# Turning attention's probabilities with VectorE and transfers instead of TensorE, and normalising after the sum

### What does this kernel compute?

```python
s = jnp.einsum('bhqd,bhkd->bhqk', q, k) * scale          # causal mask in branches 1 and 3
a = jnp.einsum('bhqk,bhkd->bhqd', softmax(s), v)
out = (g[:, 0] * a1 + g[:, 1] * a2 + g[:, 2] * a3) @ w_proj
...
fs = routing(softmax(xt @ Wr + br))                       # 4096 tokens x 64 experts, most entries zero
h = silu(xt @ Wup + bup) * (xt @ Wgate + bgate) * fs[:, :, None]
out = jnp.einsum('teh,ehd->td', h, Wdown) + fs @ bdown
```

### Which lines change?

The probabilities stay unnormalised. VectorE transposes each unit within blocks of 32 x 32, two units behind its maximum (`flip`), and 16 transfers per query tile put the blocks in place (`move`). The values of a query tile are summed per branch in PSUM; reciprocals, repeated over the value columns, are transposed by TensorE (`spread_rec`), copied by ScalarE (`rec_out`), multiplied by VectorE (`scale`) and added by GpSimd (`add_branches`) to branch 2, which has a bank of its own. Units of the two wider query tiles get their maxima one branch at a time. The rotary products go to GpSimd. Expert factors are written to DRAM and read back, each expert's row repeated over its 32 hidden units (`spread`). The router's work on a batch moves one group later.

```diff
+            def move(it, qt):                      # SyncE
+                sp.wait_ge(flipped.sem, flipped.at(it, (qt + 1) * HPG))
+                for i in range(P // SQ):
+                    for j in range(P // SQ):
+                        sp.dma_start(turned_tile(qt)[j * SQ:(j + 1) * SQ, i], flipped_tile(qt)[i * SQ:(i + 1) * SQ, j])\
+                            .then_inc(moved[qt].sem, 16)
...
+            def spread(jj, n):
+                half, m = divmod(n, HT)
+                sp.wait_ge(h_ready.sem, h_ready.at(jj, n + 1 - FRING))
+                rows = f_dram[half, m * EPT:(m + 1) * EPT, bass.ds(jj * T, T)]
+                sp.dma_start(f_slot(n), rows.unsqueeze(1).to_broadcast([EPT, HID, T]))\
+                    .then_inc(f_back[n % FRING].sem, 16)
...
-            def normalise(it, u):                  # GpSimd
-                pool.wait_ge(rec_ready.sem, rec_ready.at(it, u + 1))
-                p = probs(u)
-                pool.tensor_tensor(p, p, rec[:, u % 2].unsqueeze(2).to_broadcast([P, 2, span(u)]), ALU.mult)\
-                    .then_inc(normed.sem, 1)
+            def rope(src, cosine, sine, a, b_):    # as it was on VectorE
+                H = ROPE // 2
+                pool.tensor_tensor(a, src, cosine, ALU.mult)
+                pool.tensor_tensor(b_[..., 0:H], src[..., H:ROPE], sine[..., 0:H], ALU.mult)
+                return pool.tensor_tensor(b_[..., H:ROPE], src[..., 0:H], sine[..., H:ROPE], ALU.mult)
...
+            def add_branches(it, par, qt):
+                rows = attT[:, par, qt * P:(qt + 1) * P]
+                pool.wait_ge(selv_ready.sem, selv_ready.at(it, 1))
+                pool.wait_ge(scaled.sem, scaled.at(it, qt + 1))
+                pool.tensor_tensor(rows, rows, scaledT[:, 0], ALU.add).then_inc(half_added.sem, 1)
+                pool.wait_ge(half_added.sem, half_added.at(it, qt + 1))
+                pool.tensor_tensor(rows, rows, scaledT[:, 1], ALU.add).then_inc(att_ready.sem, 1)
...
-            def turn(it, u, start=False):          # TensorE
...
-                for a in range(2):
-                    for kb in range(u // HPG + 1):
-                        mm = pe.transpose(turn_tiles(u)[:, a, tile(kb)], probs(u)[:, a, tile(kb)], ident)
-                mm.then_inc(turned.sem, 1)
+            def spread_rec(it, qt):
+                pe.wait_ge(rec_ready.sem, rec_ready.at(it, qt + 1))
...
+                for a in range(2):
+                    mm = pe.transpose(values(qt)[:, (2 + a) * P:(3 + a) * P],
+                                      rec[:, a].rearrange("p h c -> p (h c)"), ident)
+                mm.then_inc(rec_spread.sem, 1)
...
             def weigh_values(it, g, qt):
-                pe.wait_ge(pT_ready.sem, pT_ready.at(it, (qt + 1) * HPG))
+                pe.wait_ge(moved[qt].sem, moved[qt].at(it, moved[qt].per))
                 pe.wait_ge(act_v1.sem, act_v1.at(it, 1))
+                pe.wait_ge(rec_back.sem, rec_back.at(it, qt + 1))
...
                     if u % HPG == 2:
-                        if u >= 6:
-                            weigh_values(it, g, (u - 6) // HPG)
+                        if u >= 10:
+                            weigh_values(it, g, (u - 10) // HPG)
                         elif not start:
-                            weigh_values(it - 1, g + 1, TT - 1)
+                            weigh_values(it - 1, (g - 1) % NG, (u + 6) // HPG)
...
-                mm = pe.matmul(bank(4 + s), selw[0:3 * SORT, m], fsel[:, half, m * EPT // SORT],
-                               start=True, stop=True)
-                mm.then_inc(pe_f.sem, 1)
...
+            def one_over(it, qt):                  # VectorE
...
+                for a in range(2):
+                    ins = dve.reciprocal(rec[:, a], den[:, qt % 2, :, a].unsqueeze(2).to_broadcast([P, HPG, VD]))
+                ins.then_inc(rec_ready.sem, 1)
+            def scale(it, qt):
+                dve.wait_ge(rec_back.sem, rec_back.at(it, qt + 1))
+                dve.wait_ge(summed.sem, summed.at(it, qt + 1))
+                both = scaledT[:].rearrange("p a c -> p (a c)")
+                dve.tensor_tensor(both, both, values(qt)[:, 0:2 * P], ALU.mult)\
+                    .then_inc(scaled.sem, 1)
-                dve.tensor_copy(turned_tile(qt)[:, h, :, 0:span(u)], turn_tiles(u))\
-                    .then_inc(pT_ready.sem, 1)
+            def flip(it, u, first=False):
...
+                dve.transpose(flipped_tile(qt)[:, :, h * n:(h + 1) * n],
+                              probs(u).rearrange("p a (k j r) -> p j (a k) r", j=P // SQ, r=SQ))\
+                    .then_inc(flipped.sem, 1)
```

More of the change, by code:

```diff
@@ L43 @@
 EPT = P // HID
-SORT = 32
+FRING = 4
+SQ = 32
 NBLK = B // 2
@@ L216, in probs, with piece, values @@
                 return probx[:]
-            return prob[:, u % 3 if u < 3 else (u - 4) % 3, :, 0:span(u)]
+            slot = u % 3 if u < 3 else (u - 4) % 3
+            return prob[:, slot].rearrange("p a c -> p (a c)")[:, 0:2 * span(u)].rearrange("p (a c) -> p a c", a=2)
+        def piece(u, a):
+            return u if u < NARROW else NARROW + 2 * (u - NARROW) + a
+        def values(qt):
+            return bank(4 if qt % 2 else 6)
         def score_tiles(u):
@@ L378, in keep_runs, with batch_moves @@
                 sp.dma_start(sorted_dram[tb], runs[1][:]).then_inc(runs_kept.sem, 16)
-            with sp.Fori(1, B - 1) as b:
[L381 to L390, removed]
-            sp.wait_ge(spilled.sem, 16 * (B - 1))
-            sp.dma_start(x2nT[:, 0:(B - 1) * T].rearrange("p (b c) -> p b c", c=T),
-                         x2dram[0:B - 1].rearrange("b p c -> p b c")).then_inc(ld_e.sem, 16)
-            keep_runs(B - 2)
+            sp.sem_inc(runs_kept.sem, runs_kept.base)
+            sp.sem_inc(score_kept.sem, score_kept.base)
+            for g in range(NG):
+                for qt in range(TT):
+                    move(g, qt)
+            def batch_moves(b, last):
+                for g in range(NG):
+                    if last and g == NG - 1:
+                        sp.wait_ge(act_t2.sem, act_t2.at(B * NG - 1, 1))
+                        for dst, src in loads_experts:
+                            sp.dma_start(dst, src).then_inc(ld_e.sem, 16)
+                    for qt in range(TT):
+                        move(b * NG + g, qt)
+                        if g == 0 and qt == 3:
+                            spill(b - 1)
+                        if g == 1 and qt == 1:
+                            keep_scores(b - 1)
+                keep_runs(b - 1)
+            with sp.Fori(1, B - 1) as b:
+                batch_moves(b, False)
+            batch_moves(B - 1, True)
+            sp.wait_ge(spilled.sem, 16 * (B - 1))
+            sp.wait_ge(moved[TT - 1].sem, moved[TT - 1].at(B * NG, 0))
+            x2_of = x2nT.rearrange("p (b c) -> p b c", c=T)
+            for first, end, loaded in ((0, 1, ld_x2), (NBLK, NBLK + 1, ld_x2), (1, NBLK, ld_x2_others),
+                                       (NBLK + 1, B - 1, ld_x2_others)):
+                sp.dma_start(x2_of[:, first:end], x2dram[first:end].rearrange("b p c -> p b c"))\
+                    .then_inc(loaded.sem, 16)
             sp.wait_ge(score_kept.sem, 16 * (B - 1) + score_kept.base)
@@ L424, in block_of @@
[L424 to L436, removed]
@@ L437, in _, with keep_y @@
-            block_of(NBLK - 1, True)
+            def spread(jj, n):
[4 more added lines that the diff above has]
+                    .then_inc(f_back[n % FRING].sem, 16)
+            def keep_y(jj, half):
+                sp.wait_ge(y_ready.sem, y_ready.at(jj, half + 1))
+                sp.dma_start(out.rearrange("(b t p) c -> b p t c", t=TT, p=P)[half * NBLK + jj],
+                             yout[half][:]).then_inc(stored.sem, 16)
@@ new lines, in _ @@
+            f_rows = f_dram.rearrange("h e c -> (h e) c")
+            sp.wait_ge(routed_ready.sem, 1)
+            sp.dma_start(f_rows[:, 0:T], routed[:, 0:T]).then_inc(f_kept.sem, 16)
+            sp.wait_ge(f_kept.sem, 16)
+            spread(0, 0)
+            spread(0, 1)
+            sp.wait_ge(routed_ready.sem, 2)
+            sp.dma_start(f_rows[:, T:HALF], routed[:, T:HALF]).then_inc(f_kept.sem, 16)
+            for n in range(2, 2 * HT):
+                spread(0, n)
+                if n == HT + 5:
+                    keep_y(0, 0)
@@ L438, in _ @@
+            sp.wait_ge(f_kept.sem, 32)
+            with sp.Fori(1, NBLK) as jj:
+                for n in range(2 * HT):
+                    spread(jj, n)
+                    if n == 5:
+                        keep_y(jj - 1, 1)
+                    if n == HT + 5:
+                        keep_y(jj, 0)
+            keep_y(NBLK - 1, 1)
             sp.wait_ge(stored.sem, 16 * B + stored.base)
@@ L482, in group @@
                 for u in range(NU):
[L483 to L486, removed]
+                    if u in (3, 7) and not (first and g == 0):
+                        add_branches(it - 1, (g - 1) % 2, u // HPG + 2)
```

(115 more changed lines are left out.)

362 lines of the change are left out of this document (170 added, 192 removed).

### Where does the old version spend its time?

How to read it: one execution, slowest core, us unless ns; L and a number is a source line. 1 busy time by engine, 2 the same in 40 slices (tenths; PEclk the granted TensorE clock), 3 DMA queues, 4 the chain that set the end, 5 groups by cost and what they waited for, 6 DMA issues and landing times. The chain is left out here.

```text
span 2395.2 us, 48585 instructions
## 1 busy us (share of the span) xinstructions
PE 2188.5 (91%) x16176; PEld 1471.6 (61%) x16176; DVE 1938.0 (81%) x4182; ACT 1105.3 (46%) x3105; POOL 903.1 (38%) x753
## 2 busy tenths in 40 slices
PE   5899999989999999999999999999999889179999
PEld 3566666656666666666666666666666544147666
DVE  4478778987998899789978987899888779877776
ACT  2455555545554555455545555555555477000000
POOL 1354444444544444445444444454444400000000
PEclk9899999999999999999999999999999999579999
DMA  4000000000000000000000000000000278035443
GB/s 107 1 2 2 1 6 4 2 4 6 4 2 5 8 2 1 5 8 2 1 4 8 2 2 4 8 2 2 4 8 1 87 272 305 25 109 143 138 136 95
DMA packets 54421, 91.21 MB, mean 38 GB/s; under 512 B 8416, under 2 KB 15328, under 8 KB 53920
## 3 DMA queue, kind: packets, MB, share of 16 engines
q1 hardware_dynamic: 35744, 54.52, 6.9%
q10 hardware_dynamic: 18432, 33.56, 4.8%
HBM read 47.17 MB, written 39.32 MB: 36 GB/s over the span
## 5 line engine op out<-in xcount | busy, mean ns | idle before, releaser
L448 POOL TENSOR_TENSOR prob<-prob,rec 128x768 f32<-128x768 f32 (+3 forms) x480 | 621.3, 1295 | 550.9 <-DVE rec L1489 550.8
L654 ACT ACTIVATE prob<-banks,nmax 128x384 f32<-128x384 f32 (+3 forms) x960 | 506.6, 534 | 429.3 <-DVE nmax L1480 427.7
L1480 DVE TENSOR_REDUCE nmax<-banks 128x2 f32<-128x768 f32 (+3 forms) x512 | 417.2, 815 | 101.2 <-PE banks L961 99.4
L975 PEld LDWEIGHTS banks<-cst,prob 128*128 128x128 f32 x2496 | 287.9, 143 | 185.1 <-issue 108.4
L975 PE MATMUL banks<-cst,prob 128*128 128x128 f32 x2496 | 362.6, 278 | 37.6 <-DVE pTe L1499 16.9
L959 PE MATMUL banks<-k3T,qT 128*128 128x128 f32 (+3 forms) x1024 | 390.0, 463 | 0.0
L959 PE MATMUL banks<-k1T,qT 128*128 128x128 f32 (+3 forms) x1024 | 373.2, 446 | 16.9 <-issue 16.7
L1499 DVE COPY pTo<-banks 128x512 f32<-128x512 f32 (+1 forms) x256 | 243.4, 951 | 73.6 <-PE banks L975 72.1
L454 POOL TENSOR_TENSOR qk<-ra,rb 128x512 f32<-128x512 f32 x128 | 173.8, 1358 | 276.9 <-DVE rb L1365 276.9
L961 PE MATMUL banks<-maskb,identb 128*128 128x128 bf16 x1024 | 225.1, 220 | 0.0
L959 PEld LDWEIGHTS banks<-k3T,qT 128*128 128x128 f32 x1024 | 155.7, 192 | 87.9 <-issue 71.2
(11 more groups left out here) (260 smaller groups left out, 3483.5 us busy)
## 6 DMA issues: line engine op xcount, KB each, us to landing
silu_dram<-pTo SPq DMA_DIRECT2D x128, 256.0 KB, 2.1
pTo<-silu_dram ACTq DMA_DIRECT2D x128, 256.0 KB, 2.6
x2dram<-attT SPq DMA_DIRECT2D x7, 256.0 KB, 2.0
x2nT<-x2dram SPq DMA_DIRECT2D x1, 1792.0 KB, 15.2
prob<-prob SPq DMA_DIRECT2D x48, 32.0 KB, 1.9
wide<-in_w_up SPq DMA_DIRECT2D x1, 1024.0 KB, 5.0
wide<-in_w_gt SPq DMA_DIRECT2D x1, 1024.0 KB, 7.3
out_x<-xn SPq DMA_DIRECT2D x4, 256.0 KB, 4.0
```

The source lines that it names most:

```text
L448: pool.tensor_tensor(p, p, rec[:, u % 2].unsqueeze(2).to_broadcast([P, 2, span(u)]), ALU.mult)\
L654: ins = act.activation(probs(u)[:, a], score_tiles(u)[:, a], ACT.Exp, bias=nmax[:, u % 2, a:a + 1], accum_out=den[:, u % 2, a:a + 1])
L975: mm = pe.transpose(turn_tiles(u)[:, a, tile(kb)], probs(u)[:, a, tile(kb)], ident)
L1480: dve.tensor_reduce(nmax[:, u % 2], score_tiles(u), AX.X, ALU.max, negate=True).then_inc(maxed.sem, 1)
```

### What were the times without the change?

| | before |
|---|---|
| time, median of 3 | 2396.2 us (2393.89 to 2401.06) |
| profiled execution | 2397.41 us, span 2395.2 us |
| TensorE busy | 2188.5 us (91%) |
| VectorE busy | 1938.0 us (81%) |
| ScalarE busy | 1105.3 us (46%) |
| GpSimd busy | 903.1 us (38%) |
| moved by transfers | 91.21 MB |
| granted TensorE clock, mean | 0.966 |

### What did the forecast say?

TensorE was taken to set the pace in attention and the expert stage. Attention 1650 us, 15 at its end, routing 160 and experts 250 gave about 2080 us, 8 in 10 between 2010 and 2220.

### Faster or slower?

New time over old: 1.116, so slower.

The change makes the kernel slower: 2675.8 us (median of 4 runs, 2671.33 to 2682.26) against 2397.9 us before, a ratio of 1.116 with a 95% interval of 1.113 to 1.119. The forecast was 2080 us, between 2010 and 2220. The profiled execution after has a span of 2669.5 us, 274 us more than before.

The account below looks back on a forecast made before the run.

Parts of the forecast that it names:

- the transfer share of the expert stage: Expert stage: factors' transfers double the share from 0.44 to about 0.88 of the old 276 us, giving 250 us.
- broadcast reciprocals, scalings and split maxima: Attention, VectorE: new work of about 170 us, besides 418 us of flips.
- forecast gain of about 250 us in attention: Attention: forecast to end at 1665 us, where the kernel before ended it at 1917 us.
- at the old 93%: Attention: TensorE's busy time falls from 1827 to 1489 us; at an unchanged busy share this takes 1600 us.
- almost a second bound: Attention: VectorE's work sums to near 1450 us, 90% of the 1600 us set by TensorE.
- 50 us were added for waits: Attention: waits on nearly full VectorE and on GpSimd's rotary tiles raise 1600 us to 1650 us.
- The way to a slower kernel that the forecast named: Attention: a flip takes VectorE twice a copy's time, VectorE needs 1870 us, kernel ends near 2430 us; slower 0.12.
- The price of a flip: Attention, VectorE: flips move as many elements as the copies did, so they were estimated at 418 us.
- the block transfers cause no stall of weight: Attention: 64 transfers more per group, 22 us of issues in some 51 us; no steady-state stall, 15 us at the end.
- the forecast pace: Attention: TensorE busy 1489 us within 1600 us, before 50 us of waits.

### Why was the prediction wrong?

The kernel became 278 us slower, and it stands 596 us above the forecast. By stages of the profiled execution, attention is 359 us above its forecast, the expert stage 217 and the routing 18. The two causes named first account for 250 of the 278 us; the third paragraph is about the gain in attention that was counted on.

**The main cause of the slowdown is the shape of the expert factors' transfers.** The forecast doubled the transfer share of the expert stage from 0.44 to 0.88 of the old 276 us, and so came to 250 us. This takes all 16 engines for granted. The transfer reads 4 expert rows, each repeated 32 times, with the 4 outermost. The stage took 467 us (298 before) at a share of 0.45, with VectorE waiting 247 us for factors: a stream that holds everything back while the engines look half empty. Exactly four packets were in flight 49% of the time, and fewer almost never. With the same bytes laid out as 32 x 4 rows the stage took 290 us at a share of 0.89, and the kernel 2502.2 us in place of 2675.8, 173.6 less. So the term's size was about right for a spread stream (250 forecast, 290 measured with it spread), and the step that failed was to read the mean share of 16 engines as room on each of them. The Trainium skill, page "DMA: Bandwidth & Descriptors", section "Why a DMA increments its semaphore by 16 and not by 1", says that a transfer runs on the largest number of engines up to 16 that divides the slowest dimension of both sides; that is 4 for 4 x 32 rows and 16 for 32 x 4. The traces agree with that, with 0.45 and four packets in flight against 0.89 and sixteen; which engine a packet ran on stands in no row.

**The second cause is the reciprocals.** The forecast put the broadcast reciprocals, scalings and split maxima at 170 us together. They measured 288: the reciprocals 224.7, the scalings 49, and the maxima 15 more than before. A reciprocal took 918 ns for 128 elements where 2 elements had taken 158 ns: 760 ns for 126 more elements, 6.0 ns each, against 1.05 ns in the copies (683 ns for 512 elements, 1219 ns for 1024). Taking each reciprocal once and copying it 32 times cut VectorE's rows by 134 us and the kernel to 2598.4 us. The Trainium skill, page "VectorE: DVE Perf Modes", section "Walkthrough: the 8-slice pipeline in each mode", says that a reciprocal is an iterative division, repeated 8 times; the trace agrees in kind, at 6.0 ns an element.

**The forecast gain of about 250 us in attention never came, and the step that failed is "at the old 93%".** The forecast took TensorE's busy time in attention, subtracted 375 us of transposes, added 37, and kept its busy share; VectorE at 90% of that time was "almost a second bound", and 50 us were added for waits. The busy time itself fell by less: up to the end of attention from 1791 to 1669 us, 122 us and not 338. Busy time times granted clock (0.98 before, 0.90 after) gives an estimate of the work at full clock, 1755 and 1502 us. By it three quarters of the subtraction, 253 us, took place, and the lower clock gave back about half of that. (Rows of matmuls overlap. Before, those of this stage add to 2309 us for a busy time of 1791, so subtracting whole rows takes off too much.)

And the busy share fell from 93% to 82%, because a mean over the stage hides that a group has two halves with different limits. Over 24 groups, 6.7 us of the transposes lay in the half with the wide query tiles and 5.1 us in the other. In the wide half VectorE was already busy 25.1 of 28.7 us, and the change raised that to 29.9 of 32.1. Its flips cost what the copies had cost (7.3 against 7.6 us); the reciprocals rose from 1.3 to 3.5 us, the sorting passes, of which the changed schedule puts 29 of 45 into wide halves (17 before), from 3.8 to 5.4, and the scalings brought 0.5. The forecast had no term for the moved sorting. Of the 7.4 us of rotary products that VectorE lost in a group, 6.1 had stood in the narrow half, where TensorE was the limit at 97%. So TensorE was relieved most where VectorE took over, and VectorE was relieved where it mattered less. How much less, two runs that spared VectorE work show: taking the reciprocals once, and leaving most sorting passes out, gave back 0.92 and 0.84 us of time for each us of VectorE in the wide halves, but 0.42 and 0.55 in the narrow ones. In one wide half without its passes, 4.6 us less on VectorE made it 3.8 us shorter, from 29.0 to 25.2, with as many matmuls on TensorE.

**What was not the cause.** The transfers of the flipped blocks: with a quarter of the issues TensorE's waits for them left the list, and the kernel took 2653.2 us, 22.6 less. The waits at the group boundary as such: with 34 useless transposes per group in them the clock rose from 0.90 to 0.93 over attention and the kernel took 2678.1 us, no change. The way to a slower kernel that the forecast named, a flip at twice the price of a copy, did not happen (967 against 951 ns).

**What was right.** The price of a flip, and that the block transfers cause no stall of weight.

**What stays open.** With the factor transfers spread and the reciprocals taken once, both together, the kernel takes 2425.8 us, 1.2% above the kernel before, and the halves with the wide query tiles still have VectorE busy 28.1 of 30.4 us. That the rest lies in the placing of VectorE's work between the halves is read from the windows and from the run with most sorting passes left out; moving the same work from the wide halves to the narrow ones was not tried. The price of the lower clock stays open as well. In a narrow half TensorE is busy 27.6 us at a clock of 0.91, which by the same estimate is 25.2 us of work at full clock, so up to some 2.4 us a group may hang on it (four kernels with clocks of 0.91 to 0.95 there all come to 25.1 to 25.4 us); no run raised the clock without adding work or sparing VectorE. That TensorE could reach the forecast pace with an idle VectorE was not shown either.

### What carries over to other kernels?

Before subtracting work from the bounding engine, cut a repeating group into the stretches between its big waits and ask in each which engine is full and whose work leaves it: relief counts nearly in full where it falls on the full engine of that stretch, and here for about half elsewhere. A mean share over all transfer engines says nothing about the engines that one transfer reaches; when a reader waits for transfers that are half idle, look at the order of the source's dimensions first. Take reciprocals on the distinct values and copy the result, not on a broadcast.

### What did the runs show of the hardware?

- A reciprocal on VectorE costs 158 ns for 2 elements, 194 ns for 8 and 918 ns for 128 per partition, about 6.0 ns an element; a copy that repeats 8 values to 256 elements took 515 ns.
- VectorE's transpose within 32 x 32 blocks, SBUF to SBUF in float32, takes the time of a copy out of PSUM of as many elements (967 against 951 ns for the mean of 512 and 1024).
- With 4 outermost source rows in the factor transfers the expert stage took 3.6 us a tile (467 us for 128) with the transfer engines at 0.45 and mostly four packets in flight; with 32 it took 2.3 us (290 us) at 0.89 and mostly sixteen, for the same bytes.
- SyncE's issue of a block transfer between SBUF partitions took 0.51 us at the least and 0.59 us in the median; the transfer to DRAM shown before the forecast took 0.35 us, and 0.42 us in the changed kernel.
- Filling TensorE's waits raised the granted clock at a group boundary from 0.75 to 1.00 and moved the end of the kernel by nothing that can be measured.
- The busy time of a stretch is less than the sum of its rows: 1791 us against 2309 on TensorE in attention before the change. Subtracting a whole row from the busy time takes off too much.
